# Local attention with scores three steps ahead, buffer rings of four and another order of side work

## What was changed

In part B scores are made three steps ahead of the transposes; the masked scores and the exponentials have rings of four buffers (part A keeps two steps and two buffers). ScalarE makes its exponentials, now those of step i + 2, at the end of its step i instead of those of step i + 1 at the start. In even steps TensorE makes the values ahead of the transposes. `F_RELIEF` is empty, so ScalarE still copies all transposed probabilities of part B. The shifted x (`xt_hi`, `xt_lo`) has two buffers and is made at step 14 for the batch after the next one, instead of at step 2 for the next. Projections, the turning of chunks and the pieces of the feed-forward move to other steps; the feed-forward uses only the bank `B_R`, its two down-projections stand in one step in two halves of that bank, and within a step TensorE now does projections, then the feed-forward, then the turning of chunks. What TensorE waits for ahead of the feed-forward's use of a bank is named by the chunk turned last.

```diff
-        xt_hi = sb("xt_hi", [P, S + 1], F32R)
-        xt_lo = sb("xt_lo", [P, S + 1], F32R)
+        xt_hi2 = sb("xt_hi2", [P, 2, S + 1], F32R)
+        xt_lo2 = sb("xt_lo2", [P, 2, S + 1], F32R)
+        xt_hi, xt_lo = xt_hi2[:, 0, :], xt_lo2[:, 0, :]
...
-        s_m = sb("s_m", [P, 2, 512])
-        p_e = sb("p_e", [P, 2, 512])
+        s_m = sb("s_m", [P, 4, 512])
+        p_e = sb("p_e", [P, 4, 512])
         p_t = sb("p_t", [P, 2, 512])
...
-                self.exped = sig(n + "exped", H, 2)
-                self.transposed = sig(n + "transposed", H, 2)
+                self.exped = sig(n + "exped", H, ring)
+                self.transposed = sig(n + "transposed", H, ring)
                 self.pt_even = sig(n + "pt_even", h, 1)
                 self.pt_odd = sig(n + "pt_odd", h, 1)
...
-        A = Att("w_", GH)
-        B = Att("l_", LH)
+        A = Att("w_", GH, 2, 2)
+        B = Att("l_", LH, 3, 4)
...
-        P_AT = {0: (4, 5, 6, 7, 8, 9), 1: (12, 13, 14, 15, 16, 17)}
-        T_AT = {0: (7, 9, 11, 13), 1: (15, 17, 19, 21)}
-        X_AT = 2
-
-
-        FIRST = [(0, n, n - 2 if n >= 2 else None) for n in range(6)] + [(1, n, 0 if n == 3 else None) for n in range(4)]
+        P_AT = {0: (2, 3, 4, 5, 8, 9), 1: (10, 11, 12, 13, 16, 17)}
+        T_AT = {0: (5, 7, 9, 11), 1: (13, 15, 17, 19)}
+        X_AT, X_NEXT = 14, (1, 4)
+
+
+        FIRST = [(0, n, n - 2 if n >= 2 else None) for n in range(6)] + [(1, n, n - 2 if n >= 2 else None) for n in range(4)] + [(1, 4, None)]
...
-        F_STAT, F_NORM, F_TURN, F_GELU = 8, 11, 12, 20
-        F_GATE, F_UP, F_DOWN = (16, 18, 19), (24, 26, 26), (28, 30)
-        F_BANK = {"turn": B_R, "gate": (B_R, B_R, B_P), "up": (B_R, B_R, B_P), "down": (B_R, B_R)}
+        F_STAT, F_NORM, F_TURN, F_GELU = 7, 9, 12, 22
+        F_GATE, F_UP, F_DOWN = (14, 16, 18), (24, 26, 28), 30
+        F_BANK = {"turn": B_R, "gate": (B_R, B_R, B_R), "up": (B_R, B_R, B_R), "down": B_R}
...
         def nothing(i):
             pass
+        def even(i):
+            return i % 2 == 0
+
+        A_SPANS, B_SPANS = ((0, P), (0, S)), ((0, P), (P - LOCAL, P + LOCAL))
+        F_RELIEF = ()
+
         def span(a, first, last):
-            return (range(-2 if first else 0, a.H + 3 if last else a.H),
+            return (range(-a.ahead if first else 0, a.H + 3 if last else a.H),
                     lambda h: (h >= 0 or not first) and (h < a.H or not last))
...
+        def att_values(pe, a, it, h, there, pv):
+            if there(h):
+                done = a.pt_even if h % 2 == 0 else a.pt_odd
+                pe.wait_ge(done.sem, done.after(it, h // 2 + 1))
+                if h % 2 == 0:
+                    pe.wait_ge(a.o.sem, a.o.after(it, h // 2))
+                pv(h).then_inc(a.pv.sem, 1)
...
                 before(i)
-                h = i + 2
+                h = i + a.ahead
                 if there(h):
                     pe.wait_ge(a.masked.sem, a.masked.after(it, 2 * (h - 1)))
                     scores(h).then_inc(a.scores.sem, 1)
                 beside(i)
+                if a.ahead > 2 and i % 2 == 0:
+                    att_values(pe, a, it, i - 1, there, pv)
...
                     tr(i).then_inc(a.transposed.sem, 1)
-                h = i - 1
-                if there(h):
-                    done = a.pt_even if h % 2 == 0 else a.pt_odd
-                    pe.wait_ge(done.sem, done.after(it, h // 2 + 1))
-                    if h % 2 == 0:
-                        pe.wait_ge(a.o.sem, a.o.after(it, h // 2))
-                    pv(h).then_inc(a.pv.sem, 1)
+                if a.ahead == 2 or i % 2 == 1:
+                    att_values(pe, a, it, i - 1, there, pv)
...
-                h = i + 2
+                h = i + a.ahead
                 if there(h):
                     dve.wait_ge(a.scores.sem, a.scores.after(it, h + 1))
-                    dve.wait_ge(a.exped.sem, a.exped.after(it, h - 1))
+                    dve.wait_ge(a.exped.sem, a.exped.after(it, h + 1 - a.ring))
...
                         nc.vector.tensor_tensor_reduce(
-                            out=s_m[:, t, e * w:(e + 1) * w], in0=bank[B_S[t]][:, e * w:(e + 1) * w], in1=mask,
+                            out=s_m[:, h % a.ring, e * w:(e + 1) * w], in0=bank[B_S[t]][:, e * w:(e + 1) * w], in1=mask,
                             scale=scale(t, head), scalar=floor(head), op0=ALU.add, op1=ALU.min,
                             accum_out=row_min[:, c:c + 1]).then_inc(a.masked.sem, 1)
...
-                if sink and there(i) and i % 2 == 0:
+                if sink:
+                    beside(i)
+                if there(i) and mine(i):
+                    t, (pad, w) = i % 2, spans[i % 2]
+                    done = a.pt_even if i % 2 == 0 else a.pt_odd
                     dve.wait_ge(a.transposed.sem, a.transposed.after(it, i + 1))
                     dve.wait_ge(a.pv.sem, a.pv.after(it, i - 1))
-                    nc.vector.tensor_copy(p_t[:, 0, 0:2 * P], bank[B_T[0]][:, 0:2 * P]).then_inc(a.pt_even.sem, 1)
+                    nc.vector.tensor_copy(p_t[:, t, 0:2 * (pad + w)].rearrange("p (e n) -> p e n", e=2)[:, :, 0:w],
+                                          bank[B_T[t]][:, 0:2 * (pad + w)].rearrange("p (e n) -> p e n", e=2)[:, :, 0:w],
+                                          ).then_inc(done.sem, 1)
...
@@ -480,22 +495,25 @@
                     nc.vector.tensor_tensor(o_n[:, p % 2, :].rearrange("p (c d) -> p c d", d=HD), o[:, :, 0:HD],
                                             inv.broadcast_to([P, 4, HD]), ALU.mult).then_inc(a.o.sem, 1)
-        def att_act(act, a, it, where, spans, before, beside, sink):
+        def exponentials(act, a, it, h, there, spans):
+            if there(h):
+                act.wait_ge(a.transposed.sem, a.transposed.after(it, h + 1 - a.ring))
+                t, (pad, w) = h % 2, spans[h % 2]
+                for e, (_, c) in enumerate(halves_of(h % a.H)):
+                    act.wait_ge(a.masked.sem, a.masked.after(it, 2 * h + e + 1))
...
+                last.then_inc(a.exped.sem, 1)
+
+        def att_act(act, a, it, where, spans, before, beside, sink, dve_turn):
             steps, there = where
             for i in steps:
                 before(i)
-                h = i + 1
-                if there(h):
-                    act.wait_ge(a.transposed.sem, a.transposed.after(it, h - 1))
-                    t, (pad, w) = h % 2, spans[h % 2]
-                    for e, (_, c) in enumerate(halves_of(h % a.H)):
-                        act.wait_ge(a.masked.sem, a.masked.after(it, 2 * h + e + 1))
-                        o = e * (pad + w) + pad
-                        last = nc.scalar.activation(p_e[:, t, o:o + w], s_m[:, t, e * w:(e + 1) * w], ACT.Exp,
-                                                    bias=row_min[:, c:c + 1], scale=-1.0)
-                    last.then_inc(a.exped.sem, 1)
+                if a.ahead == 2:
+                    exponentials(act, a, it, i + 1, there, spans)
                 beside(i)
-                if there(i) and (i % 2 == 1 or not sink):
+                if there(i) and not dve_turn(i):
...
                     act.wait_ge(a.ot.sem, a.ot.after(it, p + 1))
                     act.wait_ge(a.y.sem, a.y.after(it, p - 1))
                     nc.scalar.activation(o_t[:, p % 2, :], o_turned, ACT.Copy).then_inc(a.o_sb.sem, 1)
+                if a.ahead > 2:
...
                 split_qkv(0, z)
-            def shift_x(it):
+            def shift_x(it, par, begun=True):
                 act.wait_ge(lxt_ps.sem, lxt_ps.after(it, 1))
-                act.wait_ge(lp_ps.sem, lp_ps.after(it * 2, 0))
-                nc.scalar.activation(xt_hi[0:HD, 0:S], bank[B_P][0:HD, 0:S], ACT.Copy)
-                nc.scalar.activation(xt_hi[HD:P, 1:S + 1], bank[B_P][HD:P, 0:S], ACT.Copy).then_inc(lxt_hi.sem, 1)
+                if begun:
+                    act.wait_ge(lp_ps.sem, lp_ps.after((it - 1) * 2, 0))
+                nc.scalar.activation(xt_hi2[0:HD, par, 0:S], bank[B_P][0:HD, 0:S], ACT.Copy)
...
@@ -961,13 +982,13 @@
                             gelu(fi)
                     def side(i):
-                        if not last and i == X_AT:
-                            shift_x(it + 1)
                         for z, ahead, n, c4 in events(i, not last):
                             if n is not None:
                                 project(z, n, it + ahead)
                             if c4 is not None:
                                 keep_chunk(z, c4, it + ahead)
+                        if place != "last" and i == X_AT:
+                            shift_x(it + 2, e)
                         if fi is not None and i + e * LH == F_TURN:
                             affine(fi, F_BANK["turn"])
...
@@ -1182,11 +1209,11 @@
                 nc.vector.scalar_tensor_tensor(f_g[0:n, j, :], bank[b][0:n, :], b1_c[0:n, 2 * j:2 * j + 1],
                                                f_g[0:n, j, :], ALU.add, ALU.mult).then_inc(f_ac.sem, 1)
```

(127 more changed lines are left out.)

48 lines of the change are left out of this document (25 added, 23 removed).

## The computation

```python
for i in range(6):
    x = attn_layer(shift_tokens(x), Wqkv[i], q_scale[i], k_scale[i], Wo[i]) + x
    x = ffn_layer(shift_tokens(x), ln_g[i], ln_b[i], W1[i], b1[i], W2[i], b2[i]) + x
x = _layernorm(x_before + x)

def attn_layer(x, Wqkv, qs, ksc, Wo):          # 16 heads of 64, window 32
    q, k, v = split_heads(x @ Wqkv)
    q, k = rotate(l2norm(q) * qs), rotate(l2norm(k) * ksc)
    sim = where(mask, -max, 8.0 * q @ k.T)     # own block of 32 and the one before
    return merge_heads(softmax(sim) @ v) @ Wo

def ffn_layer(x, g, bln, W1, b1, W2, b2):      # inner width 341
    a, gate = split(layernorm(x, g, bln) @ W1 + b1)
    return (a * gelu(gate)) @ W2 + b2
```

## Baseline

| | |
|---|---|
| time, median of 3 | 3796.88 us (3790.09 to 3800.37) |
| profiled execution | 3793.65 us, its span 3791.8 us |
| TensorE busy | 3464.9 us, 91% |
| ScalarE busy | 2735.8 us, 72% |
| VectorE busy | 2584.7 us, 68% |
| GpSimd busy | 1808.5 us, 48% |
| mean granted TensorE clock | 0.976 |

### One profiled run, no edit

How to read it: one execution, slowest core, us unless ns; L and a number is a source line. 1 busy time by engine, 2 the same in 40 slices (tenths; PEclk the granted TensorE clock), 3 DMA queues, 4 the chain that set the end, 5 groups by cost and what they waited for, 6 DMA issues and landing times.

```text
span 3791.8 us, 93549 instructions
## 1 busy us (share of the span) xinstructions
PE 3464.9 (91%) x23496; PEld 2894.7 (76%) x23496; DVE 2584.7 (68%) x9366; ACT 2735.8 (72%) x6677; POOL 1808.5 (48%) x2082
## 2 busy tenths in 40 slices
PE   7999999999997998898999899999999899899996
PEld 6888888888885777777777777777777777777775
DVE  4666666566665777777777777777777677777775
ACT  5766676667665777777777777877777777777774
POOL 1000000000002776676666666767666666767662
PEclk9999999999997999999999999999999999999998
DMA  3000100001001000000000000000000000000000
GB/s 106 38 35 36 40 38 36 36 38 39 36 35 58 1 4 4 8 27 8 4 7 9 23 4 4 8 27 8 4 7 14 17 4 4 8 27 7 4 4 15
DMA packets 62376, 78.96 MB, mean 21 GB/s; under 512 B 30070, under 2 KB 41972, under 8 KB 60916
## 3 DMA queue, kind: packets, MB, share of 16 engines
q1 hardware_dynamic: 61940, 74.13, 5.7%
HBM read 24.85 MB, written 1.05 MB: 7 GB/s over the span
## 4 chain that ended last, share of the span: by engine, by line
PE 67%; DVE 10%; issue 10%; ACT 9%; POOL 3%; ACTq 1%; DMA 1%; DVEq 0%; SPq 0%; POOLq 0%
PE bank L1397 8%; PE bank L1370 8%; PE bank L1466 8%; PE bank L1449 7%; PE bank L439 6%; PE bank L1377 5%; PE bank L1281 5%; PE bank L1283 4%; PE bank L1282 4%; PE bank L1457 4%; PE bank L1441 4%; DVE turns L1145 3%; PE bank L431 3%; ACT qk_raw L914 2%; DVE ssum L1150 2%
## 5 line engine op out<-in xcount | busy, mean ns | idle before, releaser
L494 ACT ACTIVATE p_e<-s_m,row_min 128x128 f32<-128x128 f32 (+2 forms) x2560 | 952.9, 424 | 29.0 <-issue 22.1
L455 DVE CUSTOM_DVE_ANT_0 s_m<-bank,mask_l,q_neg 128x128 f32<-128x128 f32 (+1 forms) x1536 | 501.7, 363 | 339.4 <-PE bank L1449 329.1
L751 POOL TENSOR_TENSOR rinv<-sfl,neg_half 128x8 f32<-128x8 f32 x384 | 689.2, 1795 | 0.0
L503 ACT ACTIVATE p_t<-bank 128x256 f32<-128x256 f32 (+2 forms) x1024 | 464.5, 454 | 310.6 <-PE bank L1377 245.6
L1466 PE MATMUL bank<-v_both,p_t 128*128 128x65 f32 x4608 | 622.6, 272 | 69.9 <-DVE o_n L480 69.9
L1466 PEld LDWEIGHTS bank<-v_both,p_t 128*128 128x128 f32 x4608 | 588.9, 196 | 92.5 <-issue 89.6
L455 DVE CUSTOM_DVE_ANT_0 s_m<-bank,mask_w,sink_g 128x128 f32<-128x128 f32 (+1 forms) x1024 | 387.6, 415 | 398.0 <-PE bank L1370 396.8
L524 POOL TENSOR_TENSOR row_sink<-row_min,rows_b 128x4 f32<-128x4 f32 x256 | 51.3, 201 | 1074.9 <-DVE row_min L455 1074.9
L1449 PE MATMUL bank<-f_arena 128*128 128x256 f32 (+1 forms) x1536 | 514.5, 417 | 42.6 <-ACT f_arena L935 30.5
L749 POOL TENSOR_TENSOR r_s<-turns 128x512 f32<-128x512 f32 x384 | 523.8, 1364 | 30.8
L1141 DVE TENSOR_TENSOR turns<-qk_raw,cos_s 128x512 f32<-128x512 f32 x384 | 321.5, 837 | 275.9 <-ACT qk_raw L914 274.4
(11 more groups left out here) (153 smaller groups left out, 7018.6 us busy)
## 6 DMA issues: line engine op xcount, KB each, us to landing
w_stage<-wr_arena SPq DMA_DIRECT2D x40, 384.0 KB, 2.6
raw<-in_wqkv SPq DMA_DIRECT2D x7, 1536.0 KB, 6.1
w_stage<-wr_arena SPq DMA_DIRECT2D x40, 256.0 KB, 2.3
w_stage<-wg_arena SPq DMA_DIRECT2D x24, 384.0 KB, 2.6
w_stage<-wg_arena SPq DMA_DIRECT2D x24, 256.0 KB, 2.3
wo_l<-in_wo_l SPq DMA_DIRECT2D x12, 256.0 KB, 2.8
f_in<-x_cur SPq DMA_DIRECT2D x24, 128.0 KB
f_in<-x_cur SPq DMA_DIRECT2D x24, 127.0 KB
```

Source lines behind the costliest of these rows:

```text
L455: nc.vector.tensor_tensor_reduce(out=s_m[:, t, e * w:(e + 1) * w], in0=bank[B_S[t]][:, e * w:(e + 1) * w], in1=mask, scale=scale(t, head), ...
L494: last = nc.scalar.activation(p_e[:, t, o:o + w], s_m[:, t, e * w:(e + 1) * w], ACT.Exp, bias=row_min[:, c:c + 1], scale=-1.0)
L503: nc.scalar.activation(p_t[:, t, 0:2 * (pad + w)].rearrange("p (e n) -> p e n", e=2)[:, :, 0:w], bank[B_T[t]][:, 0:2 * (pad + w)].rearrang ...
L751: nc.gpsimd.tensor_tensor(rinv[:, buf, :], sfl[:, buf, :], neg_half[:, 0:HC], ALU.pow).then_inc(lp_inv.sem, 1)
```

## On the chip

Run time went down by 2.9%.

The changed kernel takes 3683.39 us (3681.13 to 3683.93); the kernel before, on the same chip, 3794.62 us. The ratio is 0.9705, 95% interval 0.9688 to 0.9722: 111 us or 2.9% faster. The profiled execution has a span of 3681.3 us and a mean granted clock of 0.983 (before 0.976).

A forecast was written before the change was run, and what follows sets the result against it. The prediction took TensorE's order in the local layers as the bound. Waits gone (19.9 + 17.1 + 7.0) plus half of 48.2 + 37.7 make 87 us, times 1.48 = 129, less 30: about 100 us, so 3697 us, between 3600 and 3790.

The forecast's parts named there:

- TensorE's order in the local layers sets the pace: Local layers, steady stretches: TensorE is busy 1557.8 of 1720 us, no other engine passes 77%, so its order sets the time.
- The idle time of the matmul rows, 162 us in four stretches, is all that can be won: Local layers, four steady stretches: a new order can win only TensorE's 162 us idle, counted 1.48 times over the kernel.
- The waits for the turned key chunk, the feed-forward's sum and its affine copy go, and 65 us with them: TensorE in the local layers: waits of 19.9, 17.1 and 7.0 us in the stretches vanish, 44 x 1.48 = 65 us.
- Probabilities are ready a step earlier, and half of the waits for the normalised output and for a copied projection goes: TensorE in the local layers: earlier probabilities and values ahead of even steps' transposes save half of 48.2 + 37.7 us.
- 30 us are given back in the bank shared by chunks and feed-forward: The one bank the feed-forward now shares with the chunks: new meetings there cost an estimated 30 us.
- The way to slower, VectorE's 3.6 us in a step of 3.3 and later hand-offs by ScalarE: Local layers: waits for projections and output double, 127 us more less 65 gone, 3859 us; chance of slower 0.15.

## Afterwards

### Why the prediction was right, and where it was not

The main cause: the new places of the side work (projections, the turning of chunks, the feed-forward) shortened TensorE's stops there, and scores three steps ahead in rings of four, with the values ahead of the transposes in even steps, kept the stops from coming back inside the attention. The idle time of TensorE's weight loads shows it. Outside transposes and values it is 9.0 us a batch in the kernel before and 6.0 with the change; at transposes and values together 3.7 and 4.4; the sum falls by 2.26 us, 109 us in 48 batches. With the new places, but two steps ahead, rings of two, the values last and query scales in two buffers, it is 6.0 and 6.2, and the kernel takes 3785 us, 0.9994 of the one before: the attention's own waits took back what the places had saved. Three steps ahead and rings of four (with one buffer of scales) give 0.9822, 65 us; values ahead of the transposes on top of that, which is the changed kernel, give 0.9705, 44 us more. Values ahead alone in the kernel before give 1.0006. Neither the places nor that order gain by themselves.

Point by point:

- *TensorE's order in the local layers sets the pace: right.* A steady batch takes 50.6 us instead of 52.9, and 48 batches make 110 of the 111 us. The forecast, 3697 us, lies 14 us above the 3683 us measured.
- *The idle time of the matmul rows, 162 us in four stretches, is all that can be won: the wrong row.* The matmuls' idle time explains 56 us of the gain. The weight loads' idle time, 413 us in the same stretches before, fell by 2.26 us a batch, 109 us. The rest lies in time that the matmul rows count as busy: 47.9 us a batch before and 46.8 after, for the same work.
- *The waits for the turned key chunk, the feed-forward's sum and its affine copy go, and 65 us with them: the waits went, but by themselves they brought nothing.* In the kernel with the new places, two steps ahead and query scales in two buffers the first two are gone as well and the third is 4.2 us instead of 7.0, and it is no faster than the one before (0.9994): its transposes and values idle for 6.2 us a batch instead of 3.7. That was the step that failed: a wait was counted as time although the next wait in the same chain took it over. Nor did the wait for the sum go for the reason given: put back ahead of the projection it cost nothing (3682 us).
- *Probabilities are ready a step earlier, and half of the waits for the normalised output and for a copied projection goes: wrong in its parts.* Against its copies ScalarE makes the exponentials at the same place in both kernels, but for the gelu: the end of step i, for step i + 2, is the same place as the start of step i + 1, where the kernel before makes those of step i + 2. What is ready a step earlier is the masked scores. Part of what depth pays shows in the waits: two steps ahead ScalarE waits for VectorE's row minima for 22.8 us in 32.75 batches and TensorE for exponentials for 30.6, with the change neither shows. Exponentials really made a step earlier, all else as in the changed kernel, take 3715 us, 30 us more. The copied projection's wait fell from 37.7 us to 2.8, almost all; the output's rose from 1.48 to 1.81 us a batch. Values ahead are worth 44 us, for they cover the even transposes' wait for ScalarE's copy of the turned output.
- *30 us are given back in the bank shared by chunks and feed-forward: of the size of the waits there, but no run prices them.* The new waits, of chunks for the gate's results and of the gate for a copied chunk, are (10.3 + 5.9) / 32 x 48 = 24 us. A second one was not foreseen: the values' wait for the probabilities' copy, 20.4 / 32 x 48 = 31 us.
- *The way to slower, VectorE's 3.6 us in a step of 3.3 and later hand-offs by ScalarE: it did not come.* VectorE's wait for ScalarE's copy of a projection fell from 183.6 us in 32.5 batches to 48.2 in 32. The exponentials stood behind those copies in the kernel before too, so they brought no new delay.

So the total came out by luck: terms that were too large met terms that were missing. Three things stay open. Three steps ahead with the old places wasn't tried: the last chunk of each half would be turned in the very step whose scores already need it, and TensorE would wait for itself. Nor was a kernel run with the new places, two steps ahead and the values ahead of the transposes, so the runs do not say whether that order needs the depth or the places more. And the mean granted clock rose from 0.976 to 0.983; at most some 28 us of the gain (an estimate, from the clock withheld in the two spans) may come of that, and no run separates it.

### What to carry to other kernels

In a pipeline over several engines a wait that ends last in one place is worth nothing by itself until the next one in the chain has gone too: here the places, then depth with its room, then the values' order gained 0, 1.7 and 1.2 points as they were added in that turn, and the order of the values, put first, nothing. Read TensorE's stalls from the rows of its weight loads, not from the matmuls, and add up rows that have changed places: with values ahead in the kernel before, the transposes' idle time fell from 56.8 to 7.0 us and the values' rose from 63.4 to 97.7, and the kernel took the same time. Compare an engine's stream and not the step numbers in the code: the end of one step is the start of the next. When a step moves earlier, look for the single buffer behind it whose last reader stands in a later step: here the query scales, two steps ahead, were worth 101 us.

### What the runs showed of the hardware

VectorE's rotation got faster without a change of shape: the multiplication by the sines has a median of 418 ns in both kernels, but it goes up to 1.51 us, and its mean in the steady layers fell from 591 to 492 ns. The timeline of the kernel before shows such a slow pair beside GpSimd's passes:

```profile
2535.17 0.57 POOL L747 TENSOR_SCALAR sfl<-ssum 128x8 f32<-128x8 f32 x1
2535.55 1.83 DVE L1145 TENSOR_TENSOR turns<-qk_raw,sin_s 128x256 f32<-128x256 f32 x2
2535.82 1.28 POOL L749 TENSOR_TENSOR r_s<-turns 128x512 f32<-128x512 f32 x1
```

Two multiplications take 1.83 us there instead of 0.84, and end 0.28 us behind GpSimd's second pass. The feed-forward's normalisation, moved from step 11 to 9, went the other way: 346 to 582 ns in the mean, with the same median of 343 ns. In the changed kernel it stands beside the same pass of GpSimd, and four take 2.08 us instead of 1.37 (4 x 343 ns):

```profile
1662.78 2.08 DVE L1193 TENSOR_SCALAR f_xn<-f_in,moments,rstd 128x128 f32<-128x128 f32 x4 [0.27 <-POOL rstd L658]
...
1663.25 1.27 POOL L769 TENSOR_TENSOR r_s<-turns 128x512 f32<-128x512 f32 x1
```

So a new place also changes which VectorE instructions meet GpSimd's. The Trainium skill's "SBUF — State Buffer", section "SBUF: two separate sides", says that the two engines share a pair of ports, that a GpSimd instruction or a VectorE instruction with two SBUF inputs (against a GpSimd one that reads SBUF) holds them alone, and that the other waits in full. The slow pair of multiplications, with two SBUF inputs each, agrees with it, and no run here isolated it.
